# A transformer block on eight cores: another order of the same instructions on four engines, and another split of the weight casts and subtractions among them

**Profiler page.** One profiled execution on the slowest core, in us unless ns is written; L12 is line 12 of the kernel. 1 busy time (PEld: TensorE's weight loads), 2 busy tenths in 40 slices (PEclk: granted clock), 3 DMA queues, 4 the chain that ended last, 5 costly groups with the idle time before them and its releaser, 6 DMA issues.

```text
span 139.8 us, 2210 instructions; the slowest of 8 cores (136.9 to 139.8 us)
## 1 busy us (share of the span) xinstructions
PE 112.9 (81%) x728; PEld 101.3 (72%) x728; DVE 111.7 (80%) x239; ACT 74.2 (53%) x177; POOL 78.0 (56%) x83
## 2 busy tenths in 40 slices
PE   6929999989948997977839996988256969799970
PEld 6917679978928997966828896978254848788960
DVE  0101589999999999999999997769996799847572
ACT  3103698677977495874951869663051343134600
POOL 0002438969999999998896277559202960100011
PEclk9995998899998699999997799999999999999999
DMA  3699827999999104119950000000000000000002
GB/s 109 94 346 358 313 92 209 301 339 275 255 245 379 46 0 111 76 20 248 351 167 6 0 0 0 5 2 0 0 0 0 0 2 5 0 0 0 5 0 75
DMA packets 8411, 15.50 MB, mean 111 GB/s; under 512 B 592, under 2 KB 4816, under 8 KB 8400
## 3 DMA queue, kind: packets, MB, share of 16 engines
q1 hardware_dynamic: 8400, 15.36, 36.0%
HBM read 15.09 MB, written 0.26 MB: 110 GB/s over the span
## 4 chain that ended last, share of the span: by engine, by line
DVE 48%; PE 32%; issue 7%; DMA 6%; POOL 2%; ACT 2%; SPq 1%; POOLq 0%; DVEq 0%; ACTq 0%
DVE rot L936 8%; DMA wk_raw<-in_w_k 6%; PE bank L360 6%; DVE toe L965 6%; DVE u L1032 5%; DVE z L1012 5%; PE bank L396 4%; DVE prob L946 3%; DVE rot L928 3%; PE bank L386 3%; DVE gu_hi L912 2%; PE bank L518 2%; DVE oT_lo L956 2%; PE bank L420 2%; PE bank L519 2%
## 5 line engine op out<-in xcount | busy, mean ns | idle before, releaser
L1235 POOL TENSOR_TENSOR swp<-swp,consts 128x512 f32<-128x512 f32 x16 | 23.5, 1480 | 17.3 <-ACT swp L721 17.3
L928 DVE TENSOR_TENSOR rot<-bank,consts 128x512 f32<-128x512 f32 x16 | 10.8, 679 | 10.1 <-ACT swp L721 10.1
L936 DVE TENSOR_TENSOR rot<-rot,swp 128x512 f32<-128x512 f32 x16 | 17.9, 1140 | 0.1
L720 ACT COPY swp<-bank 64x512 f32<-64x512 f32 x16 | 9.3, 584 | 15.1 <-PE bank L360 9.2
L1250 POOL TENSOR_TENSOR kv<-ctxT 128x128 f32<-128x128 f32 (+7 forms) x32 | 16.2, 539 | 0.0
L1240 POOL TENSOR_TENSOR prob<-prob,rinv 128x512 f32<-128x512 f32 x8 | 10.0, 1252 | 9.7 <-DVE rinv L952 9.7
L734 ACT ACTIVATE prob<-prob,nmax 128x128 f32<-128x128 f32 x32 | 12.5, 394 | 2.8 <-DVE nmax L946 2.8
L420 PE MATMUL bank<-probT,v 128*128 128x128 f32 x64 | 9.4, 293 | 3.9 <-DVE oT_lo L956 3.2
L965 DVE SCALAR_TENSOR_TENSOR toe<-consts,toe 128x128 f32<-128x128 f32 x16 | 12.2, 812 | 0.0
L1258 POOL TENSOR_TENSOR rstd_x<-var_x,half_neg 128x1 f32<-128x1 f32 x4 | 2.2, 552 | 17.5 <-DVE var_x L985 17.5
L396 PE MATMUL bank<-rot 128*128 128x128 f32 x64 | 8.9, 282 | 3.5 <-DVE rot L936 2.4
(11 more groups left out here) (133 smaller groups left out, 344.5 us busy)
## 6 DMA issues: line engine op xcount, KB each, us to landing
wv_raw<-in_w_v SPq DMA_DIRECT2D x4, 512.0 KB, 10.6
wo_raw<-in_w_o SPq DMA_DIRECT2D x4, 512.0 KB, 10.5
gu_raw<-in_gu SPq DMA_DIRECT2D x4, 512.0 KB, 10.1
wq_raw<-in_w_q SPq DMA_DIRECT2D x3, 512.0 KB, 7.7
wk_raw<-in_w_k SPq DMA_DIRECT2D x3, 512.0 KB, 5.7
toe<-in_toe SPq DMA_DIRECT2D x2, 640.0 KB, 7.1
toe<-in_toe SPq DMA_DIRECT2D x2, 384.0 KB, 10.9
down_raw<-in_down SPq DMA_DIRECT2D x1, 640.0 KB, 6.4
```

What stands on the lines that cost most here:

```text
L928: nc.vector.tensor_tensor(to, view(ps_qk[n % 2], 2 * LOCAL, SEQ), cos.unsqueeze(1).to_broadcast([P, 2 * LOCAL, SEQ]), ALU.mult).then_inc(s ...
L936: nc.vector.tensor_tensor(to, to, swp[n % 2], ALU.add).then_inc(rotated, 1)
L1235: nc.gpsimd.tensor_tensor(s, s, sin.unsqueeze(1).to_broadcast([P, 2 * LOCAL, SEQ]), ALU.mult).then_inc(sin_set, 1)
```

**Timings so far.**

| | before |
|---|---|
| time, median of 3 runs | 141.97 us (141.33 to 142.78) |
| profiled execution: time / span of its slowest core | 141.7 us / 139.8 us |
| spans of the 8 cores | 136.9 to 139.8 us |
| granted TensorE clock of the cores | 0.946 to 0.967 |
| busy: TensorE / VectorE / ScalarE / GpSimd | 112.9 / 111.7 / 74.2 / 78.0 us |
| busy shares of the span | 81% / 80% / 53% / 56% |

**Reference program.**

```python
# x, ctx: (16, 128, 256) float32
q, k, v = rope(x @ w_aq), rope(x @ w_ak), x @ w_av      # 16 heads of 128
p = softmax(mask(q k^T / 128));  r = (p v) @ w_ao
x = layernorm(x + r)                                     # "x1"
kv[b,h,i,j,l] = ctx[b,h,i,l] * ctx[b,h,j,l]              # 16 groups h, i and j in 8
y = causal_convolution(kv, ssm_kernel[h]) + kv * D[h]
x = layernorm(x + sum_i y[i,j] * x[i])                   # "x2"
# mixture of 8 experts, the top 2 of each token, and a shared one
x = layernorm(x + shared(x) + sum_e down_e(silu(gate_e(p_e x)) * up_e(p_e x)))
```

**Modification.** The same instructions are issued in another order on PE, DVE, ACT and POOL; the order of the loads stays. The six rounding casts that stood on DVE (q3, k2, g0, g1, g3, d1) go to ACT, and g2's comes from ACT to DVE. Subtractions (`set_lo`): DVE takes k2, v3, o1, o2, g3 and d0 from POOL, and gives gs, g2, o3 and d1 to it. Within the order, the last convolutions stand earlier, `set_o_lo(6)` and `set_o_lo(7)` stand ahead of batch 0's `upper_products`, batch 1's first layer norm ahead of batch 0's second, batch 1's products ahead of `choose(0)` and its sum ahead of `set_h(0, 0)`, and `add_down(0, *)` behind `gate_up(1, 3)`. The diff, cut; on ACT only the lines of weight casts are shown, and the early parts of PE and DVE are left out.

```diff
@@ -604,98 +604,98 @@
...
             scores(5)
+            convolve(4)
+            turn_probs(4, values_before=8)
+            scores(6)
+            convolve(5)
             out_proj(2)
-            scores(6)
-            turn_probs(4, values_before=8)
-            convolve(3)
-            mix(4)
             scores(7)
             turn_probs(5, values_before=8)
+            mix(4)
             out_proj(3)
+            mix(5)
+            turn_probs(6, values_before=8)
             out_proj(4)
-            convolve(4)
-            mix(5)
-            convolve(5)
-            turn_x1(0)
-            turn_probs(6, values_before=8)
             mix(6)
             turn_probs(7, values_before=8)
             out_proj(5)
+            turn_x1(0)
             mix(7)
             out_proj(6)
+            out_proj(7)
             turn_u(0)
-            out_proj(7)
+            turn_x1(1)
+            put_x1_back(1)
             turn_x2(0)
+            add_rows(1)
             shared_gate_up(0)
             gate_up(0, 0)
-            turn_x1(1)
             gate_up(0, 1)
             gate_up(0, 2)
+            turn_u(1)
             gate_up(0, 3)
-            put_x1_back(1)
-            add_rows(1)
             turn_h(0, 0)
             turn_h(0, 1)
-            turn_u(1)
-            add_down(0, 0)
-            add_down(0, 1)
             turn_x2(1)
             put_x2(1)
-            turn_h(0, 2)
             shared_gate_up(1)
             gate_up(1, 0)
             gate_up(1, 1)
             gate_up(1, 2)
+            gate_up(1, 3)
+            turn_h(0, 2)
+            add_down(0, 0)
+            add_down(0, 1)
+            add_down(0, 2)
             turn_h(1, 0)
-            gate_up(1, 3)
-            gate_up(1, 4)
-            add_down(0, 2)
             turn_h(1, 1)
             turn_h(1, 2)
+            gate_up(1, 4)
+            add_down(1, 0)
             turn_h(1, 3)
-            add_down(1, 0)
             add_down(1, 1)
             add_down(1, 2)
             add_down(1, 3)
@@ -809,99 +809,104 @@
...
             set_hi("q1")
...
             set_hi("k1")
...
             set_hi("v1")
...
             set_hi("q2")
...
+            set_hi("k2")
...
             set_hi("v2")
...
+            set_hi("o2")
+            set_hi("gs")
+            set_hi("q3")
...
-            set_hi("gs")
...
             set_hi("o0")
             set_hi("k3")
...
+            set_hi("o1")
...
+            set_hi("g1")
...
             set_hi("v3")
...
-            set_hi("o2")
...
-            set_hi("o1")
...
-            set_hi("g2")
+            set_hi("d1")
+            set_hi("o3")
...
+            set_hi("g3")
...
-            set_hi("o3")
...
+            set_hi("g0")
...
-            set_hi("d0")
...
+            set_hi("d0")
...
@@ -1098,126 +1103,123 @@
...
             rotate(4)
-            set_hi("k2")
             invert(0)
+            rotate(5)
+            add_skip(CONV[1])
+            mask_max(1)
             set_lo("v1")
-            rotate(5)
+            set_lo("q2")
             scale(6)
-            set_lo("q2")
-            mask_max(1)
+            set_lo("k2")
+            invert(1)
+            rotate(6)
             scale(7)
-            rotate(6)
-            add_skip(CONV[1])
             rotate(7)
-            set_hi("q3")
             set_lo("v2")
-            set_o_lo(0)
-            invert(1)
             scale(8)
+            set_lo("q3")
+            add_skip(CONV[2])
+            mask_max(2)
             scale(9)
             rotate(8)
-            add_skip(CONV[2])
+            set_lo("o0")
             rotate(9)
+            set_o_lo(0)
+            scale(10)
             set_lo("k3")
-            set_lo("o0")
-            mask_max(2)
-            scale(10)
-            set_lo("q3")
-            set_hi("g1")
             scale(11)
+            invert(2)
             rotate(10)
             rotate(11)
-            invert(2)
-            set_o_lo(1)
+            set_lo("o2")
             scale(12)
             mask_max(3)
-            set_lo("gs")
+            set_o_lo(1)
+            rotate(12)
             scale(13)
-            set_hi("g0")
+            invert(3)
+            rotate(13)
             add_skip(CONV[3])
-            invert(3)
-            rotate(12)
-            rotate(13)
-            set_hi("d1")
+            set_lo("v3")
             scale(14)
+            scale(15)
             rotate(14)
-            scale(15)
             rotate(15)
             set_o_lo(2)
+            mask_max(4)
+            set_lo("o1")
             add_skip(CONV[4])
-            mask_max(4)
-            set_lo("d1")
-            set_o_lo(3)
+            add_skip(CONV[5])
             invert(4)
             mask_max(5)
-            add_skip(CONV[5])
-            set_hi("g3")
-            set_lo("o3")
+            mask_max(6)
             invert(5)
-            mask_max(6)
+            set_o_lo(3)
+            invert(6)
+            mask_max(7)
             set_o_lo(4)
-            mask_max(7)
-            set_lo("g2")
-            invert(6)
+            set_lo("g3")
+            invert(7)
+            set_o_lo(5)
             add_x(0)
             moments_of("x1", 0, x1[0])
+            set_hi("g2")
             normalise("x1", 0, x1[0], x1[0]).then_inc(x1_set, 1)
-            invert(7)
-            set_o_lo(5)
+            set_o_lo(6)
             last_products(0)
+            set_o_lo(N - 1)
             upper_products(0, 0, GDIM)
-            set_o_lo(6)
+            moments_of("x1", 1, ps_r[1])
             sum_products(0)
-            set_o_lo(N - 1)
+            normalise("x1", 1, x1[1], ps_r[1]).then_inc(x1_set, 1)
             moments_of("x2", 0, ps_n[0][:, DIM:])
+            upper_products(1, 0, ROWS_TURNED[1])
             normalise("x2", 0, x2[0], ps_n[0][:, DIM:]).then_inc(x2_set, 1)
-            moments_of("x1", 1, ps_r[1])
+            last_products(1)
             set_x2T_lo(0)
-            normalise("x1", 1, x1[1], ps_r[1]).then_inc(x1_set, 1)
+            upper_products(1, ROWS_TURNED[1], GDIM)
+            choose(0)
             set_shared_h(0)
-            choose(0)
             set_probs(0)
-            upper_products(1, 0, ROWS_TURNED[1])
-            last_products(1)
+            sum_products(1)
             set_h(0, 0)
             set_h(0, 1)
-            upper_products(1, ROWS_TURNED[1], GDIM)
+            moments_of("x2", 1, ps_n[1][:, DIM:])
             set_h(0, 2)
-            sum_products(1)
+            normalise("x2", 1, x2[1], ps_n[1][:, DIM:]).then_inc(x2_set, 1)
+            set_x2T_lo(1)
+            set_h(0, 3)
             set_hT_lo(0, 0)
-            moments_of("x2", 1, ps_n[1][:, DIM:])
             set_hT_lo(0, 1)
-            normalise("x2", 1, x2[1], ps_n[1][:, DIM:]).then_inc(x2_set, 1)
-            set_h(0, 3)
-            set_x2T_lo(1)
+            set_lo("d0")
             choose(1)
             set_probs(1)
             set_shared_h(1)
+            set_hT_lo(0, 2)
             set_h(1, 0)
-            set_hT_lo(0, 2)
             set_h(1, 1)
             set_h(1, 2)
             set_h(1, 3)
-            set_h(1, 4)
+            add_x2(0)
             set_hT_lo(1, 0)
             set_hT_lo(1, 1)
+            set_h(1, 4)
+            moments_of("out", 0, o_tok[0])
             set_hT_lo(1, 2)
+            normalise("out", 0, o_tok[0], o_tok[0]).then_inc(out_set, 1)
             set_hT_lo(1, 3)
-            add_x2(0)
-            moments_of("out", 0, o_tok[0])
             moments_of("out", 1, ps_d[1])
-            normalise("out", 0, o_tok[0], o_tok[0]).then_inc(out_set, 1)
             normalise("out", 1, o_tok[1], ps_d[1]).then_inc(out_set, 1)
 
         @block.gpsimd
@@ -1272,45 +1274,43 @@
             times_sin(1)
             times_sin(2)
             times_sin(3)
-            make_kv(0)
             times_sin(4)
             times_sin(5)
+            make_kv(0)
             normalise_probs(0)
-            set_lo("k2")
+            make_kv(1)
             times_sin(6)
             times_sin(7)
-            make_kv(1)
+            normalise_probs(1)
+            make_kv(2)
             times_sin(8)
-            normalise_probs(1)
             times_sin(9)
-            make_kv(2)
             times_sin(10)
             times_sin(11)
-            make_kv(3)
-            set_lo("v3")
-            normalise_probs(2)
             times_sin(12)
             times_sin(13)
+            normalise_probs(2)
             normalise_probs(3)
             times_sin(14)
             times_sin(15)
-            set_lo("o1")
-            set_lo("o2")
+            make_kv(3)
             normalise_probs(4)
+            set_lo("g1")
+            normalise_probs(5)
+            set_lo("o3")
+            normalise_probs(6)
+            normalise_probs(7)
+            set_lo("gs")
+            set_rstd("x1", 0)
+            lower_products(0, 0, POOL_COLUMNS)
+            set_rstd("x1", 1)
+            set_lo("g2")
             set_lo("g0")
-            normalise_probs(5)
```

(141 more changed lines are left out.)

**Outcome.** Change in run time: -3.5%.

| | before | after |
|---|---|---|
| time, median (lowest to highest) | 142.38 us (141.33 to 143.91, 4 runs) | 137.09 us (136.70 to 139.05, 4 runs) |
| ratio after / before | | 0.965, 95% interval 0.958 to 0.972 |
| profiled execution: time / span of its slowest core | 141.7 / 139.8 us | 139.05 / 137.3 us |
| busy: TensorE / VectorE / ScalarE / GpSimd | 112.9 / 111.7 / 74.2 / 78.0 us | 116.1 / 95.6 / 77.8 / 68.1 us |

The account below looks back on a forecast made before the run. The prediction took VectorE (DVE) to bound the kernel from 40 to 80 us. From 142.0 us it took 2.8 (half of a 5.5 us saving ahead of the first norm) and 0.5 behind it: 138.7 us, range 136.2 to 141.6.

Parts of the forecast that it names:

- VectorE bounds the kernel from 40 to 80 us, and work taken from it brings the first norm forward: Ahead of batch 0's first norm: VectorE busy 39.4 of 40 us; about 5.5 us less work there brings the norm forward.
- Half of VectorE's saving is realised, 2.8 us: Ahead of the first norm: 2.8 of 5.5 us gained; TensorE at 16.7 of 20 us and waits between engines take the rest.
- GpSimd's four subtractions fewer shorten the wait of `rotate`: In attention: GpSimd, full from 40 to 60 us, loses four subtractions of 2.4 us or more, shortening `rotate`'s wait.
- From the first norm to the second VectorE's sum hardly changes, so 0.5 us: Behind the first norm: TensorE's 3.2 us wait for `set_o_lo(6)` goes, but VectorE is the longer path, so 0.5 us gained.
- The expert stage gives nothing: Expert stage: batch 1's products come earlier, `choose(0)` later; TensorE's total behind them is the same, so no gain.
- The strongest way to the other side: Held-up gates, batch 0 experts and second norm, plus TensorE starved in attention, give 143.6 us; slower by over 1%: chance 0.09.

**Why the prediction was right, and where a step of it missed.**

The main cause is the new split within the new order: the weight casts that went to ScalarE and, above all, the subtractions of weights that changed places between VectorE and GpSimd. With the old split put back in the new order the kernel took 149.8 us instead of 137.1; with the subtractions alone put back it took 148.2 us, with the casts alone 139.6. The order by itself does not gain: with the old split it is 7 us slower than before (142.9 us on that chip). And the split did not gain by itself in the form tried: in the old order, with the subtraction of the weight d0 left on GpSimd, the kernel took 144.0 us beside 144.1 for before on that chip. The new split takes load from VectorE and long subtractions from GpSimd; a GpSimd subtraction stretches the VectorE work on SBUF beside it (the products with y take 1.90 us alone and 4.04 us beside one) and keeps TensorE waiting for what stands behind it in GpSimd's queue. The new order puts the subtractions that GpSimd keeps beside work on VectorE that they do not hold up.

The prediction was 138.7 us, with 136.2 to 141.6, and 137.1 us was measured: the direction was right, and a gain of 3.3 us was forecast where 5.3 us came. Its terms were partly off, and some errors cancelled.

- **VectorE bounds the kernel from 40 to 80 us, and work taken from it brings the first norm forward: right, the load mis-sized.** The load taken off was counted as 5.5 us, from the casts' and subtractions' own durations, without g2's cast, which came to VectorE ahead of the norm (0.68 us). In the first 90 us of core 0 VectorE's busy time fell from 74.0 to 62.8 us, 11.2 us. Part of the rest is that the six casts took 9.0 us there and not 6.9; the larger part is unchanged instructions that got shorter: the rotation's addition from 1.15 to 0.90 us, sixteen times, the toe update from 0.70 to 0.53 us. The trace of before already held it: a cast of 1,024 columns took 0.68 us in one place and 2.85 us in another, and the slow one lay on a GpSimd subtraction of 2.42 us.
- **Half of VectorE's saving is realised, 2.8 us: near as a number, in part by luck.** The saving was twice what was counted, and less than half of it was realised: the norm came 1.6 us earlier in the profiled execution, 4.2 us earlier in a kernel with the same code up to there that ran at a higher granted clock. TensorE took over as the bound, with 19.7 of 20 us busy from 60 to 80 us on core 0.
- **GpSimd's four subtractions fewer shorten the wait of `rotate`, the rotation's addition: wrong place.** `rotate` had waited 0.1 us in all. What shrank were durations on VectorE, and TensorE's waits for the normalised probabilities, which had stood behind the long subtractions in GpSimd's queue: 2.3 us on core 0 before, 3.4 us with the subtractions alone put back, none after.
- **From the first norm to the second VectorE's sum hardly changes, so 0.5 us: this is the step that failed.** On batch 0 that stretch took 14.45 us before and 13.0 us after, 1.45 us less, and VectorE's upper products in it, eight products with y, fell by 2.8 us, from 4.70 to 1.90 us. Most of that is that no GpSimd subtraction runs beside them: with a single subtraction moved back ahead of them they took 4.04 us and the second norm came 2.1 us later. The rest goes with GpSimd's own products: beside those alone the upper products took 2.56 us. TensorE's 3.2 us wait for VectorE's `set_o_lo(6)` did go; in its place it waits 5.3 us for the product sum, with no attention work left to fill it.
- **The expert stage gives nothing: nearly right, as the balance of two larger terms.** From batch 0's second norm batch 1's product sum came 4.0 us sooner (12.5 to 8.55 us), with batch 1's first norm now ahead of that stretch and `set_h(0, *)` behind it. The last stretch grew by 2.65 us (14.85 to 17.5), since TensorE has `add_down(0, *)` there now and is busy without a gap from 115.6 to 130 us on core 0. In all, 30.3 us became 29.1.
- **The strongest way to the other side, batch 1's products ahead of `choose(0)` and GpSimd's two subtractions ahead of the second norm's `rstd`: did not happen.** `choose(0)` stood behind 3.3 us of batch 1's products, and VectorE then still waited 1.4 us for the gate from ScalarE (core 0), so those did not hold it up. Batch 0's gated products came 8.5 us after its second norm instead of 7.0 us, behind batch 1's sum, but TensorE did not wait for them. The two subtractions ran from 96.42 to 101.10 us, beside the 4.1 us sum, and the variance that `rstd` needs was ready only at 101.6 us. The last part, ScalarE's later casts starving TensorE, was not seen either: ScalarE rose to 17.9 of 20 us from 60 to 80 us while TensorE stood at 19.7.

The Trainium skill, "SBUF — State Buffer", section "Who interferes with whom", states the lock: a VectorE instruction with two SBUF inputs contends with a GpSimd instruction that reads SBUF, casts and `tensor_scalar` can hold the shared port pair too, `tensor_reduce` never does on trn2, and the one that comes second blocks wholly. The traces agree in each part: the products (1.90 against 4.04 us), the cast (0.68 against 2.85), the 128x8 `tensor_scalar` pair (0.48 us alone against 2.88), and the reduction, 4.12 us without GpSimd beside it and 4.10 us with. The cast of 2.85 us began 0.12 us behind the GpSimd subtraction and ended 0.55 us after it, close to the 0.68 us it takes alone, as a full block would have it.

With the subtractions alone put back, some 4 of the 11 us lie behind the first norm and are the lock; the 6.3 us ahead of it are mostly TensorE's waits for the probabilities (3.4 us, largely the queue) and for a stretched toe update (2.1 us). What stays open: why the new order with the old split reaches the first norm 6 us later than the old order does, whether the full split would gain in the old order (there d0's subtraction, left on GpSimd, and g1's were in the way), and how much of the first norm's gain belongs to the clock of the single profiled execution.

**What to carry to other kernels.**

Cost a move between VectorE and GpSimd by what runs beside it, not by its own duration: look in the timeline for the same instruction at two durations, and for the GpSimd instruction under the longer one. Give long elementwise work on SBUF to GpSimd where VectorE reads PSUM (the rotation's scaling took 0.68 us before and after), reduces (4.1 us either way) or idles, and not ahead of a short operation that TensorE waits for. Moving one such instruction alone can move the clash, as it did when g3's subtraction alone was put later (some 2 us gained and lost again), so test order and placement together.

**What the runs showed of the hardware.**

- A rounding subtraction of 128x1024 float32 takes 2.4 us on GpSimd and 1.21 us on VectorE undisturbed; the rounding cast takes 1.05 us on ScalarE and 0.68 us on VectorE undisturbed.
- A GpSimd subtraction of 2.4 to 2.6 us cost the operations on VectorE that met it up to 2.1 to 2.2 us (products 1.90 to 4.04 us, a cast 0.68 to 2.85). A pair with 8 columns took 0.48 us alone, 0.89 us beside GpSimd's products, and 2.88 us beside a subtraction and those products.
- After TensorE had stood idle for 5.3 us, the mean granted clock was 0.58 of full speed from 100 to 110 us on core 0, so for most of that stretch the lower of its two levels, 1.2 and 2.4 GHz. The 512-column products at 106.5 to 108.2 us took 0.63 us each, those from 108.8 us on 0.39 us.
